# Tanh layer of a graph network: the split and transposition of the numbers per edge in the first half of a step, and `dots` with its own load

## The chip, the cores and the metric

The kernel runs on one core of a Trainium2 chip. The metric is the device time of one execution in microseconds (us). An engine is named as in the profile: PE (TensorE, with PEld for its weight loads), DVE (VectorE), ACT (ScalarE), POOL (GpSimd), SP (SyncE, which issues most of the loads).

## The reference, cut to what matters

Four layers of a graph network follow each other on 12500 nodes and 400000 edges sorted by target. Only the second, the Tanh layer, is touched:

```
xs = concat([x[edge_src, :8], x[edge_dst, :8]])                     # 16 numbers of an edge
xv = concat([x[edge_src, 8:], x[edge_dst, 8:]]).reshape(E, 16, 3)   # 16 vectors of an edge
y1, y2 = _sph(edge_vec)                                             # from the unit vector of the edge
h = sqrt(2) * relu(emb @ W1 / sqrt(10))
w = (h @ W2 / 4).reshape(E, 7, 16, 8)                               # seven 16 x 8 matrices per edge
s_out = PW_S * (einsum(xs, wa_s) + INV_SQRT3 * einsum(xv, y1, wb_s))
g_out = PW_S * (einsum(xs, wa_g) + INV_SQRT3 * einsum(xv, y1, wb_g))
v_out = PW_V * (INV_SQRT3 * einsum(xs, y1, wc) + INV_SQRT3 * einsum(xv, wd) + einsum(xv, y2, W3J121, we))
s_act, gates = TANH_GAIN * tanh(s_out), TANH_GAIN * tanh(g_out)
edge_ftr = concat([s_act, gates * v_out]) * norm                    # 32 numbers of an edge
return segment_sum(edge_ftr, edge_dst)
```

## The kernel before

The 400000 edges are cut into 625 groups of 640 (five tiles of 128 edges, one edge per partition). `window_pass_1` runs all engines as one pipeline over the groups: in a step `n` each engine's `step` works on up to seven groups, and `at(k)` is the group `n - k`. So a group passes through the layer in seven steps. Nothing is scheduled by a program: the order within `step` is the order on the engine, and an engine waits at semaphores in that order. `done` waits for the group itself, `free` for an older group that used the same buffer, `arrived` for loads.

The way of one group, with its place in the steps:

- Step 0: SP loads the indices `idx` and, among others, the node rows and the embedding; POOL gathers the source rows, one indirect DMA per tile, five to a group (`gather_rows`).
- Step 1: DVE makes the one-hot of the targets (`wg.one_hot`), PE multiplies it with the node rows (`wg.product`) and makes the hidden layer (`p_he`), ACT copies both kinds of rows into `x32` (numbers) and `v16` (vectors) and the hidden layer into `he`. SP loads `unit`, `weight` and `negrel` once `msg_ready` of an older group is there, which DVE's `along_products` gives. POOL multiplies `v16` with the unit vectors (`dots`).
- Step 2: DVE sums `dots` into `x32` (the reduction). The 32 numbers of an edge are split into three bf16 parts: ACT copies the high part, DVE subtracts (`rest`), ACT copies the middle part, DVE subtracts again (the low part). PE transposes all three parts into `p_xt`, ACT copies them out as `xt`. `p_xt` and `p_he` are the same PSUM space.
- Step 3: for each of five tiles PE expands `xt` (`expand`), DVE multiplies the result with the hidden layer (`tile_products`), PE contracts the product (`contract`) into `p_sgt`, ACT copies (`activate`).
- Step 4: PE turns the result back (`p_out`), ACT makes the tanh (`bent`) and copies `along`, DVE makes the gates, PE makes the vector weights (`vector_weights`).
- Step 5: DVE makes `gated`, the mix product, three vector products and along, PE sums the edges (`sum_edges`), DVE folds the sum (`fold`).
- Step 6: PE sums the quarters and DVE adds the window to the node's sum (`w.add_window`), whose address is loaded into a register first.

The lines that set who waits for whom around the change are these: on POOL, `dots` waits for `loaded_b` (three loads, `negrel` the last), for the two copies of rows, and for a tile product of an older group by `wait_count(pool, prod_ready, g.times(T, 4 - 2 * T))`; on PE the transposes stand last in a step, and the first expansion first, behind `done(pe, xt_ready, g)`; on SP the indices of the next group stand behind `unit`, `weight` and `negrel`, which wait for `msg_ready`.

Of the kernel before, what the change touches and what calls it, by code (L numbers as in the profile page):

```python
# [32 lines left out]
P = 128  # L33
# [1669 lines left out]
def window_pass_1(nc, a):  # L1703
# [9 lines left out]
    with ExitStack() as ctx:  # L1713
# [15 lines left out]
        unit = [sb(f"unit{s}", [P, T, 3]) for s in range(UNROLL)]  # L1729
        weight = [sb(f"weight{s}", [P, T]) for s in range(UNROLL)]  # L1730
# [13 lines left out]
        gated = sb("gated", [P, T, 8])  # L1744
# [11 lines left out]
        pick_b = sb("pick_b", [P, 4, P], BF16)  # L1756
        idx_in = [sem(f"idx_in{s}") for s in range(UNROLL)]
# [14 lines left out]
        def _(sp):  # L1772
# [5 lines left out]
            def step(at):  # L1778
                if g := at(0):
# [3 lines left out]
                    sp.dma_start(idx[s][:], pick(a["src"], k)).then_inc(idx_in[s], 16)  # L1783
                    free(sp, wg.rows_ready, g, UNROLL)
# [14 lines left out]
        def _(pool):  # L1799
# [9 lines left out]
            def step(at):  # L1809
# [20 lines left out]
        def _(dve):  # L1830
# [39 lines left out]
            def gates(g):  # L1870

                s2 = g.slot(2)
                done(dve, bent_ready, g)
# [4 lines left out]
            def gated_weights(g):  # L1878
# [4 lines left out]
                free(dve, msg_ready, g, 1)  # L1883
                vec.tensor_mul(gated[:], along[s2][:], gate[s2][:, :, 8:16]).then_inc(gated_ready, 1)
# [10 lines left out]
            def along_products(g):  # L1895
                s, to = g.slot(UNROLL), mix[g.slot(2)]
                done(dve, gated_ready, g)
                vec.tensor_mul(to[:, :, :, 17:SLOT].rearrange("p t w (k u) -> p t w k u", u=9)[:, :, :, :, 8], spread(gated[:], [P, T, 8, 3], 3),
# [11 lines left out]
            def step(at):  # L1910
                if g := at(5):
                    gated_weights(g)
                if g := at(1):
                    arrived(dve, loaded_a, g, LOADS_A)
                    wg.one_hot(dve, g)
                if g := at(3):
                    tile_products(g, 0)
                if g := at(5):
                    vector_products(g, 0, 1)
                if g := at(6):  # L1920
                    w.add_window(dve, g)
                if g := at(2):
                    done(dve, dots_ready, g)
                    free(dve, low_ready, g, 2)
                    vec.tensor_reduce(x32[g.slot(2)][:, :, 16:32], dots[g.slot(2)][:], AX.X, ALU.add).then_inc(q_ready, 1)
                if g := at(3):
                    tile_products(g, 1)
# [3 lines left out]
                if g := at(2):  # L1931
                    s2 = g.slot(2)
                    done(dve, high_ready, g)
                    free(dve, low_ready, g, 2)
                    vec.tensor_sub(rest[s2][:], x32[s2][:], xs[s2][:, :, 0, :]).then_inc(rest_ready, 1)
# [4 lines left out]
                if g := at(2):  # L1940
                    s2 = g.slot(2)
                    done(dve, mid_ready, g)
                    vec.tensor_sub(xs[s2][:, :, 2, :], rest[s2][:], xs[s2][:, :, 1, :]).then_inc(low_ready, 1)
# [10 lines left out]
        def _(act):  # L1954
# [6 lines left out]
            def step(at):  # L1961
                if g := at(4):
                    activate(g, 4, T)
                    arrived(act, loaded_b, g, LOADS_B)
                    w.one_hot(act, g, negrel[g.slot(UNROLL)])
                if g := at(2):
# [3 lines left out]
                    nc.scalar.copy(xs[s2][:, :, 0, :], x32[s2][:]).then_inc(high_ready, 1)  # L1970
                if g := at(4):
# [13 lines left out]
                if g := at(2):  # L1985
                    s2 = g.slot(2)
                    done(act, rest_ready, g)
                    nc.scalar.copy(xs[s2][:, :, 1, :], rest[s2][:]).then_inc(mid_ready, 1)
# [312 lines left out]
```

## Time and profile before

| | |
|---|---|
| time, median of 3 runs (lowest to highest) | 14783.98 us (14781.77 to 14784.81) |
| time of the profiled execution | 14780.48 us |
| its span | 14778.3 us |
| first and last `gated` of the Tanh layer, from the span's start | 4513.9 us, 9872.1 us |
| granted TensorE clock, 4490 to 9876 us | 0.99 |
| busy in that stretch of 5386 us: PE, DVE, ACT, POOL | 4721, 4965, 3146, 4034 us |
| one gather on POOL in the whole program: shortest, median, longest | 938, 944, 2165 ns |

Busy times of an engine add up its instructions without their overlaps; waits, register instructions and the issue of transfers are not in them. The layer takes 36% of the span.

### The profile page before, as it was taken

Reading aid. Unit: us, or ns where it says so; the run is one execution under the profiler, and the core shown is the slowest. Engines: PE = TensorE matmul, PEld = TensorE weight load, DVE = VectorE, ACT = ScalarE, POOL = GpSimd, SP = SyncE. Lnnn points to the kernel's source line nnn. Section 1 sums busy time; section 2 is a strip of 40 time slices with the busy share of each in tenths; the row PEclk is TensorE's granted clock in tenths of the full one; section 3 lists DMA queues with packets and bytes.
Section 4 is the critical chain, followed back from the end, with each engine's and each line's share of the span. In section 5 each row is a group of like instructions: output and inputs, shape, how many; then the busy total and the mean of one; then the engine's idle time right before and its main releaser. Section 6 shows DMA issues by size and latency. Waiting matters only on the chain. (4 is left out here: it accounts for less than half of the span.)

```text
span 14778.3 us, 442290 instructions
## 1 busy us (share of the span) xinstructions
PE 11784.9 (80%) x118719; PEld 8905.6 (60%) x119342; DVE 12013.9 (81%) x30815; ACT 7538.8 (51%) x23572; POOL 10735.3 (73%) x10550
## 2 busy tenths in 40 slices
PE   1555555555557888888888888887899999999999
PEld 1444444444445666666666666675677777777777
DVE  5777777777767999999999999986577777777776
ACT  0555555555544555555555555546644444444443
POOL 4777777777757777777777777747777777777775
PEclk8666666666668999999999999988899999999999
DMA  3555555555542222222222222217611111111111
GB/s 95 84 87 87 87 87 87 87 87 87 87 64 44 35 36 35 35 35 35 36 35 35 35 36 35 35 23 252 199 25 25 25 25 25 25 25 25 25 25 24
DMA packets 2705893, 840.25 MB, mean 57 GB/s; under 512 B 2232498, under 2 KB 2650073, under 8 KB 2704124
## 3 DMA queue, kind: packets, MB, share of 16 engines
q1 hardware_dynamic: 2212179, 616.76, 20.9%
q0 software_dynamic: 312320, 178.52, 9.6%
q10 hardware_dynamic: 181250, 43.25, 1.3%
q8 instruction: 66, 1.08, 0.0%
q14 instruction: 78, 0.64, 0.0%
HBM read 610.22 MB, written 226.58 MB: 57 GB/s over the span
## 5 line engine op out<-in xcount | busy, mean ns | idle before, releaser
L1401 POOL DMA_INDIRECT w_rows<-table,w_idx x9375 | 9630.9, 1027 | 2976.6 <-issue 2799.7
L1384 PE MATMUL w_p_deg<-w_hot_lo,w_hot_row 128*128 128x196 bf16 x6250 | 1802.0, 336 | 1562.5 <-DVE w_hot_lo L1329 1490.8
L1637 PE MATMUL w_p_w<-w_w,w_ht 128*128 128x256 f32 x12500 | 3033.3, 390 | 0.0
L1637 PEld LDWEIGHTS w_p_w<-w_w,w_ht 128*128 128x128 f32 x12500 | 2272.8, 190 | 404.3 <-issue 0.2
L1867 DVE TENSOR_TENSOR w_prod<-w_p_xe,w_he 128x512 f32<-128x512 f32 x3125 | 2128.9, 681 | 52.0 <-PE w_p_xe L2024 44.3
L1619 ACT ACTIVATE w_ht<-w_p_h 128x512 f32<-128x512 f32 x1875 | 851.1, 526 | 2270.6 <-PE w_p_h L1651 2270.6
L1358 ACT CAST w_counts<-w_p_count 128x784 uint8<-128x784 f32 x1875 | 1248.5, 706 | 1444.9 <-PE w_p_count L1385 1430.1
L1384 PEld LDWEIGHTS w_p_deg<-w_hot_lo,w_hot_row 128*128 128x128 bf16 x6250 | 833.7, 133 | 1690.8 <-issue 1598.8
L1385 PE MATMUL w_p_count<-w_hot_lo,w_hot_row 128*128 128x196 bf16 x6250 | 1814.5, 337 | 0.0
L2024 PE MATMUL w_p_xe<-w_xt,w_pick_b 128*128 128x128 bf16 x12500 | 1251.1, 223 | 565.5 <-ACT w_xt L2013 565.5
L1189 ACT ACTIVATE w_dist<-row_iota,w_negrel 128x32 f32<-128x32 f32 x6250 | 1459.2, 318 | 0.0
L2024 PEld LDWEIGHTS w_p_xe<-w_xt,w_pick_b 128*128 128x128 bf16 x12500 | 712.1, 98 | 1161.6 <-ACT w_xt L2013 486.8
L1959 ACT COPY w_sgt<-w_p_sgt 128x512 f32<-128x512 f32 x1250 | 532.7, 426 | 1680.8 <-PE w_p_sgt L2052 1666.5
L1329 DVE TENSOR_TENSOR w_hot_lo<-w_p_iota,w_pair 128x1960 bf16<-128x1960 f32 x625 | 1366.5, 2186 | 0.0
L2052 PE MATMUL w_p_sgt<-w_prod,w_wc 128*32 128x128 f32 x25000 | 1327.1, 284 | 1.5 <-DVE w_prod L1867 0.9
L1573 DVE TENSOR_TENSOR w_mix<-w_p_w,w_x 128x256 f32<-128x256 f32 x1875 | 706.6, 377 | 433.8 <-PE w_p_w L1637 343.4
L1893 DVE TENSOR_TENSOR w_mix<-w_mix,w_v 128x320 f32<-128x320 f32 x1875 | 1056.2, 590 | 0.1
L1578 DVE TENSOR_TENSOR w_mix<-w_p_w,w_sv 128x192 f32<-128x192 f32 x3125 | 983.5, 348 | 0.0
L1324 DVE TENSOR_TENSOR w_hot_row<-w_p_iota,w_pair 128x1280 bf16<-128x1280 f32 x625 | 924.2, 1479 | 0.0
L1147 ACT ACTIVATE w_dist<-row_iota,w_negrel 128x32 f32<-128x32 f32 x3125 | 730.5, 309 | 302.2 <-issue 275.0
L2075 PE MATMUL w_p_wv<-w_stack,w_sgt 128*128 128x64 f32 x6250 | 830.5, 280 | 46.6 <-ACT w_sgt L1959 0.4
L1385 PEld LDWEIGHTS w_p_count<-w_hot_lo,w_hot_row 128*128 128x128 bf16 x6250 | 837.9, 134 | 46.7
(225 smaller groups left out, 20574.3 us busy)
## 6 DMA issues: line engine op xcount, KB each, us to landing
counts<-w_counts SPq DMA_DIRECT2D x1250, 122.5 KB
d_small<-counts SPq DMA_DIRECT2D x388, 392.0 KB
w_rows<-table,w_idx POOLq DMA_INDIRECT x9375
w_rel_row<-rel_row SPq DMA_DIRECT2D x625, 120.0 KB
w_edge<-e SPq DMA_DIRECT2D x625, 80.0 KB
w_idx<-src SPq DMA_DIRECT2D x1875, 2.5 KB
w_negrel<-negrel SPq DMA_DIRECT2D x1875, 2.5 KB
w_nodes<-split SPq DMA_DIRECT2D x1875, 2.0 KB
```

Source lines behind the costliest of these rows:

```text
L1189: last = self.nc.scalar.activation(dist[:, t, :], self.a["row_iota"][:, 0:WIN], ACT.Abs, bias=negrel[:, t:t + 1])
L1329: vec.tensor_tensor(hot_lo[s2][:], spread(p_iota[:, P:], [P, PAIRS_G, SRC_LO], 1), spread(pair[s][:, :, 1], [P, PAIRS_G, SRC_LO], 2), ALU. ...
L1358: nc.scalar.copy(counts[s][:, 2 * b0:2 * b1, :].rearrange("q (b i) l -> q b (i l)", i=2), p_count[:, b0:b1, 0:2 * SRC_LO]).then_inc(count_ ...
L1384: nc.tensor.matmul(p_deg[:], hot_row[s2][:, b, :], hot_lo[s2][:, b, :], start=False, stop=False, skip_group_check=True)
L1385: last = nc.tensor.matmul(p_count[:, b // 2, b % 2 * SRC_LO:(b % 2 + 1) * SRC_LO], hot_row[s2][:, b, :], hot_lo[s2][:, b, :], start=True, ...
L1401: pool.indirect_dma_start(out=rows[:, t, :], out_offset=None, in_=table[0:N, :], in_offset=bass.IndirectOffsetOnAxis(ap=idx[:, t:t + 1], a ...
L1578: last = vec.tensor_mul(to[:, t, SCALAR:MIX].rearrange("p (k w u) -> p k w u", k=3, u=9)[:, :, :, 0:8], spread(pw[:, t - t0, 192:256].rear ...
L1637: last = nc.tensor.matmul(p_w[(g.base * len(BANKS) + bank) % WBANKS][:, (t - t0) * 256:(t - t0 + 1) * 256], ht[g.slot(UNROLL)][:, k, t * P ...
L1867: vec.tensor_mul(prod[b][:], p_xe[b][:].rearrange("p (i e) -> p i e", e=P), spread(he[g.slot(UNROLL)][:, t * P:(t + 1) * P], [P, 4, P], 1) ...
L1893: vec.tensor_mul(to[:, :, :, 17 + 9 * k:25 + 9 * k], to[:, :, :, 0:8], spread(v16[s][:, :, 0:8, k], [P, T, 8, 8], 2))
L2024: last = nc.tensor.matmul(p_xe[b][:, i * P:(i + 1) * P], pick_b[:, i, :], xt[g.slot(2)][:, t * P:(t + 1) * P], start=True, stop=True)
L2052: last = nc.tensor.matmul(p_sgt[QUAD * i:QUAD * (i + 1), t % 4 * P:(t % 4 + 1) * P], wc[:, i, :], prod[b][:, i, :], start=True, stop=True)
```

## The change

Five things are edited, all in `window_pass_1`.

1. The split and the transposes move to the first half of a step. On DVE the reduction of `dots` stands right behind the mix product, then the addition of the window, tile product 0, `rest`, the one-hot, a vector product, the low part, and only then tile product 1. On ACT both copies of the split follow each other, the copy of `xt` stands ahead of the one-hot of the window. On PE the transposes stand behind the product of the node rows; the hidden layer's matmuls, which use the same PSUM space, stand behind `vector_weights`.
2. `dots` no longer waits for a tile product, nor for `loaded_b`: the unit vectors are loaded a second time into tiles of their own, `ahead`, a step sooner.
3. `gated` is made a step sooner, between tile products 2 and 3, into two buffers.
4. The gates wait for `loaded_b`, since no other wait on DVE covers it now.
5. On ACT the copies of the source rows, of the gates' column and of the hidden layer change places.

```diff
@@ tiles and semaphores
+        ahead = [sb(f"ahead{s}", [P, T, 3]) for s in range(UNROLL)]
-        gated = sb("gated", [P, T, 8])
+        gated = [sb(f"gated{s}", [P, T, 8]) for s in range(2)]
+        ahead_in = [sem(f"ahead_in{s}") for s in range(UNROLL)]
@@ SP, at(0), behind the load of idx
+                    free(sp, dots_ready, g, UNROLL)
+                    sp.dma_start(ahead[s][:].rearrange("p t c -> p (t c)"), pick(a["unit"], k)).then_inc(ahead_in[s], 16)
@@ POOL, at(1)
-                    arrived(pool, loaded_b, g, LOADS_B)
+                    arrived(pool, ahead_in, g, 16)
                     done(pool, src_copied, g)
                     done(pool, dst_copied, g)
                     free(pool, q_ready, g, 2)
-                    wait_count(pool, prod_ready, g.times(T, 4 - 2 * T))
-                    nc.gpsimd.tensor_mul(dots[s2][:], v16[s][:], spread(unit[s][:], [P, T, MUL1, 3], 2)).then_inc(dots_ready, 1)
+                    nc.gpsimd.tensor_mul(dots[s2][:], v16[s][:], spread(ahead[s][:], [P, T, MUL1, 3], 2)).then_inc(dots_ready, 1)
@@ DVE, helpers
             def gates(g):
+                arrived(dve, loaded_b, g, LOADS_B)
...
-            def gated_weights(g):
+            def gated_part(g):
                 s2 = g.slot(2)
                 done(dve, along_ready, g)
                 done(dve, gate_ready, g)
-                free(dve, msg_ready, g, 1)
-                vec.tensor_mul(gated[:], along[s2][:], gate[s2][:, :, 8:16]).then_inc(gated_ready, 1)
+                free(dve, msg_ready, g, 2)
+                vec.tensor_mul(gated[s2][:], along[s2][:], gate[s2][:, :, 8:16]).then_inc(gated_ready, 1)
+            def gated_weights(g):
+                s2 = g.slot(2)
+                done(dve, gated_ready, g)
                 done(dve, wv_ready, g)
@@ DVE, step, as it is after
                 if g := at(5):
                     gated_weights(g)
+                if g := at(2):
+                    done(dve, dots_ready, g)
+                    free(dve, low_ready, g, 2)
+                    vec.tensor_reduce(x32[g.slot(2)][:, :, 16:32], dots[g.slot(2)][:], AX.X, ALU.add).then_inc(q_ready, 1)
+                if g := at(6):
+                    w.add_window(dve, g)
                 if g := at(3):
                     tile_products(g, 0)
+                if g := at(2):
+                    vec.tensor_sub(rest[s2][:], x32[s2][:], xs[s2][:, :, 0, :]).then_inc(rest_ready, 1)
+                if g := at(1):
+                    wg.one_hot(dve, g)
                 if g := at(5):
                     vector_products(g, 0, 1)
+                if g := at(2):
+                    vec.tensor_sub(xs[s2][:, :, 2, :], rest[s2][:], xs[s2][:, :, 1, :]).then_inc(low_ready, 1)
                 if g := at(3):
                     tile_products(g, 1)
                 if g := at(5):
                     vector_products(g, 1, 3)
                     along_products(g)
+                if g := at(4):
+                    gates(g)
                 if g := at(3):
                     tile_products(g, 2)
                 if g := at(4):
-                    gates(g)
+                    gated_part(g)
                 if g := at(3):
                     tile_products(g, 3)
@@ PE, step, as it is after, behind contract(g, 0) and expand(g, 2)
                 if g := at(1):
                     wg.product(pe, g)
+                if g := at(2):
+                    done(pe, low_ready, g)
+                    free(pe, xt_ready, g, 1)
+                    done(pe, he_ready, g)
+                    for e in range(T):
+                        last = nc.tensor.matmul(p_xt[:, e * P:(e + 1) * P], ...
                 if g := at(3):
                     contract(g, 1)
                     expand(g, 3)
                 if g := at(4):
                     vector_weights(g)
+                if g := at(1):
+                    free(pe, xt_ready, g, 1)
+                    free(pe, he_ready, g, 1)
+                    for c0, c1 in ((0, 512), (512, GE)):
+                        last = nc.tensor.matmul(p_he[:, c0:c1], ...
                 if g := at(5):
                     w.sum_edges(pe, g, lambda t: tile(g, t), lambda q: quarter(g, q))
```

Three places show how instructions moved. The names in the rows are the tiles above with `w_` ahead; line numbers of the changed kernel are up to 12 higher. The first place is DVE's queue at the beginning of a step. Before, from the mix product (L1887) to the reduction of `dots`:

```order
L1887 TENSOR_TENSOR w_mix<-w_p_wv,w_gate 128x40x16
L1691 TENSOR_SCALAR w_hot_t<-w_rel_row,node_iota 96x640
L1865 REGISTER_ALU
L1867 TENSOR_TENSOR w_prod<-w_p_xe,w_he 128x512
L1893 TENSOR_TENSOR w_mix<-w_mix,w_v 128x40x8
L1213 ISA
L1213 TENSOR_LOAD base_sb
L1213 ISA x2
L1217 ISA
L1217 TENSOR_TENSOR acc_t<-acc_t,w_p_low 96x32
L764 REGISTER_ALU
L1925 TENSOR_REDUCE w_x<-w_dots 128x5x16
```

After, from the reduction on, which now stands right behind the mix product:

```order
L1925 TENSOR_REDUCE w_x<-w_dots 128x5x16
L1213 ISA
L1213 TENSOR_LOAD base_sb
L1213 ISA x2
L1217 ISA
L1217 TENSOR_TENSOR acc_t<-acc_t,w_p_low 96x32
L1868 REGISTER_ALU
L1870 TENSOR_TENSOR w_prod<-w_p_xe,w_he 128x512
L1934 TENSOR_TENSOR w_rest<-w_x,w_xs 128x160
L1691 TENSOR_SCALAR w_hot_t<-w_rel_row,node_iota 96x640
L1902 TENSOR_TENSOR w_mix<-w_mix,w_v 128x40x8
L1943 TENSOR_TENSOR w_xs<-w_rest,w_xs 128x5x32
```

The reduction has moved ahead of the address load of the addition (L1213), the one-hot and tile product 0; `rest`, the one-hot, a vector product and the low part now stand in a row.

The second place is DVE's queue in the second half of the step. Before, from the second and third vector product to the fold (the COPY and its TENSOR_REDUCE):

```order
L1893 TENSOR_TENSOR w_mix<-w_mix,w_v 128x40x8 x2
L1898 TENSOR_TENSOR w_mix<-w_gated,w_unit 128x40x3
L1935 TENSOR_TENSOR w_rest<-w_x,w_xs 128x160
L1865 REGISTER_ALU
L1867 TENSOR_TENSOR w_prod<-w_p_xe,w_he 128x512
L1875 SCALAR_TENSOR_TENSOR w_gate<-w_bent,w_weight 128x80
L1943 TENSOR_TENSOR w_xs<-w_rest,w_xs 128x5x32
L1865 REGISTER_ALU
L1867 TENSOR_TENSOR w_prod<-w_p_xe,w_he 128x512
L1906 COPY w_held<-w_p_low 128x72
L1907 TENSOR_REDUCE w_held<-w_p_low 128x24
```

After, the same stretch:

```order
L1902 TENSOR_TENSOR w_mix<-w_mix,w_v 128x40x8 x2
L1907 TENSOR_TENSOR w_mix<-w_gated,w_unit 128x40x3
L1879 SCALAR_TENSOR_TENSOR w_gate<-w_bent,w_weight 128x80
L1868 REGISTER_ALU
L1870 TENSOR_TENSOR w_prod<-w_p_xe,w_he 128x512
L1888 TENSOR_TENSOR w_gated<-w_along,w_gate 128x40
L1868 REGISTER_ALU
L1870 TENSOR_TENSOR w_prod<-w_p_xe,w_he 128x512
L1915 COPY w_held<-w_p_low 128x72
L1916 TENSOR_REDUCE w_held<-w_p_low 128x24
L1868 REGISTER_ALU
```

`rest` and the low part have left it, the gates have moved ahead of tile product 2, and `gated` has come in.

The third place is PE's queue from the product of the node rows (`w_nodes`) to the end of the step. Before, with the hidden layer (`w_emb`) near the beginning and the transposes (`w_ident_b`) last:

```order
L1698 MATMUL w_p_low<-w_nodes,w_hot_t 128x32 x5
L2090 MATMUL w_p_he<-w_emb,w_w 128x512
L2090 MATMUL w_p_he<-w_emb,w_w 128x128
L2052 MATMUL w_p_sgt<-w_prod,w_wc 32x128 x4
L2024 MATMUL w_p_xe<-w_xt,w_pick_b 128x128 x4
L2034 MATMUL w_p_wv<-w_wv,w_he 128x128 x5
L1202 MATMUL w_p_low<-w_mix,w_hot 32x288 x4
L1205 MATMUL w_p_low<-w_mix,w_hot 32x72 x4
L2052 MATMUL w_p_sgt<-w_prod,w_wc 32x128 x4
L2024 MATMUL w_p_xe<-w_xt,w_pick_b 128x128 x4
L2052 MATMUL w_p_sgt<-w_prod,w_wc 32x128 x4
L2111 MATMUL w_p_he<-w_ident_b,w_xs 96x128 x5
```

After, from the same product to the sums of the edges (`w_mix`):

```order
L1698 MATMUL w_p_low<-w_nodes,w_hot_t 128x32 x5
L2102 MATMUL w_p_he<-w_ident_b,w_xs 96x128 x5
L2063 MATMUL w_p_sgt<-w_prod,w_wc 32x128 x4
L2035 MATMUL w_p_xe<-w_xt,w_pick_b 128x128 x4
L2045 MATMUL w_p_wv<-w_wv,w_he 128x128 x5
L2115 MATMUL w_p_he<-w_emb,w_w 128x512
L2115 MATMUL w_p_he<-w_emb,w_w 128x128
L1202 MATMUL w_p_low<-w_mix,w_hot 32x288 x4
L1205 MATMUL w_p_low<-w_mix,w_hot 32x72 x4
```

The transposes have moved from the end of the step to a place ahead of the second contraction; the hidden layer's matmuls have moved behind `vector_weights` (`w_wv`), right ahead of the sums.

## Rows read from the trace of the kernel before

**Rows 1.** Groups of DVE, 4600 to 9800: busy us, mean ns | idle before.
```profile
L1867 DVE TENSOR_TENSOR w_prod<-w_p_xe,w_he 128x512 f32<-128x512 f32 x3027 | 2061.9, 681 | 38.3 <-PE w_p_xe L2024 31.0 <-issue 0.2
L1893 DVE TENSOR_TENSOR w_mix<-w_mix,w_v 128x320 f32<-128x320 f32 x1815 | 1022.4, 590 | 0.0
L1887 DVE TENSOR_TENSOR w_mix<-w_p_wv,w_gate 128x640 f32<-128x640 f32 x606 | 492.1, 812 | 0.0
L1884 DVE TENSOR_TENSOR w_gated<-w_along,w_gate 128x40 f32<-128x40 f32 x606 | 328.1, 541 | 0.0
L1691 DVE TENSOR_SCALAR w_hot_t<-w_rel_row,node_iota 96x640 bf16<-96x640 bf16 x605 | 263.9, 436 | 0.0
L1925 DVE TENSOR_REDUCE w_x<-w_dots 128x80 f32<-128x240 f32 x605 | 235.6, 389 | 0.0
L1907 DVE TENSOR_REDUCE w_held<-w_p_low 128x24 f32<-128x216 f32 x606 | 226.1, 373 | 0.0
L1898 DVE TENSOR_TENSOR w_mix<-w_gated,w_unit 128x120 f32<-128x120 f32 x605 | 218.9, 362 | 0.0
L1943 DVE TENSOR_TENSOR w_xs<-w_rest,w_xs 128x160 bf16<-128x160 f32 x605 | 191.1, 316 | 0.0
L1935 DVE TENSOR_TENSOR w_rest<-w_x,w_xs 128x160 f32<-128x160 f32 x605 | 188.9, 312 | 0.0
L1906 DVE COPY w_held<-w_p_low 128x72 f32<-128x72 f32 x606 | 141.2, 233 | 350.5 <-PE w_p_low L1205 308.6 <-issue 41.3
L1875 DVE SCALAR_TENSOR_TENSOR w_gate<-w_bent,w_weight 128x80 f32<-128x80 f32 x605 | 138.6, 229 | 0.0
L1217 DVE TENSOR_TENSOR acc_t<-acc_t,w_p_low 96x32 f32 x605 | 105.9, 175 | 0.0
```

**Rows 2.** Groups of PE in the same stretch, the expansion.
```profile
L2024 PE MATMUL w_p_xe<-w_xt,w_pick_b 128*128 128x128 bf16 x12106 | 1209.6, 223 | 548.2 <-ACT w_xt L2013 548.2
```

**Rows 3.** Tile gated: ns min/median/max, first and last start.
```profile
L1884 DVE TENSOR_TENSOR w_gated<-w_along,w_gate x625: 189/598/1084, 4513.9 to 9872.1; 128x40 f32<-128x40 f32 x157
```

**Rows 4.** Groups of POOL in the same stretch, the product dots.
```profile
L1825 POOL TENSOR_TENSOR w_dots<-w_v,w_unit 128x240 f32<-128x240 f32 x606 | 390.8, 645 | 307.0 <-DMA w_negrel<-negrel 301.3
```

**Rows 5.** Timeline: start us, us, engine; a gather beside DVE's products.
```profile
7012.07 1.12 DVE L1893 TENSOR_TENSOR w_mix<-w_mix,w_v 128x320 f32<-128x320 f32 x2
...
7012.28 2.16 POOL L1401 DMA_INDIRECT w_rows<-table,w_idx  x1 [0.30 <-issue]
...
7013.09 0.38 DVE L1898 TENSOR_TENSOR w_mix<-w_gated,w_unit 128x120 f32<-128x120 f32 x1
...
7013.30 0.33 DVE L1935 TENSOR_TENSOR w_rest<-w_x,w_xs 128x160 f32<-128x160 f32 x1
```

**Rows 6.** Timeline: along, the index load, the gather that waited.
```profile
7021.92 0.35 DVE L1898 TENSOR_TENSOR w_mix<-w_gated,w_unit 128x120 f32<-128x120 f32 x1
...
7024.44 0.33 SPq L1783 DMA_DIRECT2D w_idx<-src  x1
...
7026.76 0.97 POOL L1401 DMA_INDIRECT w_rows<-table,w_idx  x1 [0.73 <-DMA w_idx<-src]
```

**Rows 7.** Timeline: from PE's contraction of tile 1 to the fold.
```profile
7013.00 0.22 PE L2090 MATMUL w_p_he<-w_emb,w_w 128*128 128x128 bf16 x1
...
7013.14 0.42 PE L2052 MATMUL w_p_sgt<-w_prod,w_wc 128*32 128x128 f32 x8
...
7015.00 0.69 PE L1202 MATMUL w_p_low<-w_mix,w_hot 128*32 128x288 f32 x8
...
7015.88 0.23 DVE L1906 COPY w_held<-w_p_low 128x72 f32<-128x72 f32 x1 [0.68 <-PE w_p_low L1205]
```

**Rows 8.** Waits of SyncE's queue, 4600 to 9800: us, times, longest.
```profile
SPq L1792 <- DVE w_mix L1898: 1161.4, 605, 3.6
```

**Rows 9.** Line of add_window's address load: ns min/median/max, first and last start.
```profile
L1213 DVEq TENSOR_LOAD <-base_sb x1250: 299/305/321, 4523.8 to 14710.6; - x179
...
L1213 DVEq SEQ_ASSERT  x1250: 23/23/39, 4524.4 to 14711.2; - x179
```

More of the change, by code:

```diff
@@ L1938, in step @@
                 if g := at(4):
-                    gates(g)
[L1940 to L1943, printed above, removed]
+                    gated_part(g)
                 if g := at(3):
@@ L1970, in step @@
                     nc.scalar.copy(xs[s2][:, :, 0, :], x32[s2][:]).then_inc(high_ready, 1)
+                    done(act, rest_ready, g)
+                    nc.scalar.copy(xs[s2][:, :, 1, :], rest[s2][:]).then_inc(mid_ready, 1)
                 if g := at(4):
@@ L1985, in step @@
                 if g := at(2):
-                    s2 = g.slot(2)
-                    done(act, rest_ready, g)
-                    nc.scalar.copy(xs[s2][:, :, 1, :], rest[s2][:]).then_inc(mid_ready, 1)
+                    done(act, xt_mm, g)
+                    wait_count(act, xe_ready, g.times(T, -T))
+                    nc.scalar.copy(xt[g.slot(2)][0:SPLIT * 32, :], p_xt[:, 0:GE]).then_inc(xt_ready, 1)
+                if g := at(4):
+                    arrived(act, loaded_b, g, LOADS_B)
+                    w.one_hot(act, g, negrel[g.slot(UNROLL)])
                 if g := at(1):
@@ L1996, in step @@
                     nc.scalar.copy(v16[s][:, :, 0:8, :].rearrange("p t u k -> p t (u k)"), rows[s][:, :, 8:32]).then_inc(src_copied, 1)
-                    done(act, he_mm, g)
-                    wait_count(act, prod_ready, g.times(T, T - T * UNROLL))
-                    free(act, wv_ready, g, UNROLL)
-                    nc.scalar.activation(he[s][:], p_he[:, 0:GE], ACT.Relu, scale=0.2 ** 0.5 / 4.0).then_inc(he_ready, 1)
                 if g := at(4):
@@ L2006, in step @@
                     nc.scalar.copy(mix[s2][:, :, :, 16], gate[s2][:, :, 0:8]).then_inc(gate_copied, 1)
+                if g := at(1):
+                    done(act, he_mm, g)
+                    wait_count(act, prod_ready, g.times(T, T - T * UNROLL))
+                    free(act, wv_ready, g, UNROLL)
+                    nc.scalar.activation(he[g.slot(UNROLL)][:], p_he[:, 0:GE], ACT.Relu, scale=0.2 ** 0.5 / 4.0).then_inc(he_ready, 1)
                 if g := at(3):
@@ L2009, in step @@
                     activate(g, 0, 4)
-                if g := at(2):
-                    done(act, xt_mm, g)
-                    wait_count(act, xe_ready, g.times(T, -T))
-                    nc.scalar.copy(xt[g.slot(2)][0:SPLIT * 32, :], p_xt[:, 0:GE]).then_inc(xt_ready, 1)
             pipeline(act, step)
@@ L2086, in step @@
                     wg.product(pe, g)
-                    free(pe, he_ready, g, 1)
-                    free(pe, xt_ready, g, 2)
-                    for c0, c1 in ((0, 512), (512, GE)):
-                        last = nc.tensor.matmul(p_he[:, c0:c1], hidden.weights[:], hidden.emb[s][:, c0:c1], start=True, stop=True)
-                    last.then_inc(he_mm, 1)
+                if g := at(2):
[3 more added lines that the diff above has]
+                    for e in range(T):
+                        last = nc.tensor.matmul(p_xt[:, e * P:(e + 1) * P], xs[g.slot(2)][:, e, :, :].rearrange("p s i -> p (s i)"),
+                                                ident_b[:], start=True, stop=True)
+                    last.then_inc(xt_mm, 1)
                 if g := at(3):
@@ L2096, in step @@
                     vector_weights(g)
+                if g := at(1):
+                    s = g.slot(UNROLL)
+                    free(pe, xt_ready, g, 1)
+                    free(pe, he_ready, g, 1)
+                    for c0, c1 in ((0, 512), (512, GE)):
+                        last = nc.tensor.matmul(p_he[:, c0:c1], hidden.weights[:], hidden.emb[s][:, c0:c1], start=True, stop=True)
+                    last.then_inc(he_mm, 1)
                 if g := at(5):
@@ L2105, in step @@
                     contract(g, 3)
-                if g := at(2):
-                    done(pe, low_ready, g)
-                    free(pe, xt_ready, g, 1)
-                    pe.wait_ge(he_ready, g.times(1, 2 if at(1) else 1))
-                    for e in range(T):
-                        last = nc.tensor.matmul(p_xt[:, e * P:(e + 1) * P], xs[g.slot(2)][:, e, :, :].rearrange("p s i -> p (s i)"),
-                                                ident_b[:], start=True, stop=True)
-                    last.then_inc(xt_mm, 1)
             pipeline(pe, step)
```

28 lines of the change are left out of this document (10 added, 18 removed).

## The prediction

> **What bounds the kernel now.** I read the groups of the Tanh layer first, in a stretch well inside it. The line of the first mix product ran 606 times in 5200 us [rows 1], so a step takes 8.58 us there; the layer has 625 steps, and nothing outside it is touched by the edit. VectorE's (DVE's) rows sum to 9.27 us a step, because each instruction starts some 0.08 us before the last one has ended, and it idles only 350.5 us (0.58 a step) before the fold and 38.3 us elsewhere [rows 1]. So DVE is nearly full, but it is not what sets the step: the fold waits for TensorE (PE), and PE in turn idles 548.2 us, 0.90 us a step, before its first expansion, every time until ScalarE (ACT) has copied `xt` [rows 2]. That is a closed ring: PE's transpose stands last in its step, ACT copies it, PE's next step can't begin until that is done, and everything behind it (contraction, `vector_weights`, the sums, the fold) is late by as much.
>
> Two smaller losses lie beside the ring. The product `gated` takes 189 ns at best, but 541 ns in the mean [rows 1, 3]: it collides with `dots` on GpSimd (POOL), also a product of SBUF operands. And POOL idles 301.3 us before `dots`, 0.5 us a step, until the load of `negrel` lands [rows 4].
>
> POOL needs a closer look, since it has little left. A gather alone takes 0.97 us and the next follows 0.30 later [rows 5, 6], so a quiet step is 5 x 0.97 + 4 x 0.30 + 0.65 for `dots` [rows 4] + about 0.2 around it (an estimate), 6.9 us. It is not quiet. In [rows 5] a gather starts at 7012.28, while DVE runs four products of SBUF operands without a gap (7012.07 to 7013.63); it ends at 7014.44, 0.81 after the last of them, and takes 2.16 us. I call such a run of DVE instructions a block, and take it that a gather which starts inside one ends 0.81 after the block's end.
>
> **The change, part by part.**
>
> *Transposes and their copy moved.* The ring is cut: `xt` is copied before the middle of the step, so the 0.90 us before the first expansion go. What is late next is the fold. I count from the start of `add_window`'s addition, with every DVE row's mean less 0.08 [rows 1]. The new order gives tile product 0 at 0.10, `rest` 0.70, one-hot 0.93, vector product 0 1.29, the low part 1.80 to 2.12, tile product 1 2.04 to 2.72, vector products 2.64 and 3.15, along 3.66 to 4.02, gates 3.94 to 4.17, tile product 2 4.09, `gated` (0.19) 4.69, tile product 3 4.80, and the fold from 5.40. PE contracts tile 1 at 2.77; from there to the first sum took 1.86 us (7013.14 to 7015.00), and from that to the fold 0.88 [rows 7]. The hidden layer's matmuls now lie between: the shorter of the two takes 0.22 [rows 7], I take 0.3. The fold starts at 2.77 + 1.86 + 0.3 + 0.88 = 5.81, a wait of 0.4. Behind it come tile product 4 at 6.25, the mix product 6.85, the reduction 7.58 and the next addition at 7.89. **If only DVE and PE counted, the step would be 7.9 us.** ACT's two copies of the split, if they take what DVE's products on the same tile take (0.31, [rows 1]), are there 0.3 us before their users: the high part at 0.4 against 0.70, the middle part at 1.4 against 1.80. So I cost ACT's new order at nothing; a late copy would move both blocks and the fold alike.
>
> *`dots` reads its own copy of `unit`.* The wait of 0.5 us for `negrel` goes [rows 4]; so does the collision, since `dots` now falls on DVE's products that read PSUM: 0.35 us of DVE a step, already taken above. The load costs SyncE (SP) one more issue, about 0.5 us with what is around it, and SP idles 1161.4 us, 1.9 a step, for along [rows 8]. It stands behind the indices, so it delays no gather. I cost it at nothing; without that cover it would push the index load of the step after.
>
> *The reduction of `dots` comes first in the step.* Before, the one-hot, a tile product, a vector product and the addition stood between the mix product and it (0.36 + 0.60 + 0.51 + 0.10, [rows 1]). So POOL must now deliver 1.6 us sooner in a step, and the addition's address load stands right behind the reduction on DVE's queue: the load takes 305 ns, and the check behind it starts 0.6 us after it [rows 9]. While the reduction waits, this load can't start. With the register and semaphore instructions around it I take 0.85 us from a late `dots` to the addition (at least 0.6 by the rows), where 0.31 would do if `dots` were early.
>
> *Blocks.* DVE's SBUF products used to stand in one long run and three short ones. Now there are two long ones: A from 0.70 to 2.12 and B from 2.64 to 4.17. Gathers start 1.27 apart, so each block usually catches one.
>
> **POOL's step after the change.** The indices of the next gathers go out behind along: along ended at 7022.27 and the gather that waited for them began at 7026.76 [rows 6], 4.5 us later (with an index load that was issued sooner, about 4.1). In the new order along ends at 4.02, so the first gather starts at 8.1 to 8.5 at the soonest, which is 0.2 to 0.6 in a following step after one of 7.9: just before A. Then gather 1 falls into A and ends at 2.12 + 0.81 = 2.93, gather 2 starts at 3.23 in B and ends at 4.98, gathers 3 and 4 end at 6.25 and 7.52, `dots` runs to 8.21, and the next addition comes at 8.21 + 0.85 = 9.06; with 0.6 in place of 0.85, 8.8. I take 8.9 for such a long step. After it the indices are long there: gather 0 starts some 0.15 behind `dots`, at 8.36, which is -0.70 in the next step, and gather 1 at 0.57, ahead of A. Gather 2 is caught by A (2.93), gather 3 by B (4.98), `dots` ends at 6.94, and 6.94 + 0.85 = 7.8 is inside 7.9: a short step. Then the indices are late again. **Long and short steps alternate: (8.9 + 7.9) / 2 = 8.4 us**, 0.18 below 8.58. Times 625 this is 113 us. The profiled execution took 14780.5 us (span 14778.3), 3.5 under the median of the three runs; 14780.5 - 113 = 14668, and I say 14670.
>
> **The rivals.**
>
> *POOL does not decide.* Then the step is 7.9 us and the time 14780.5 - 0.68 x 625 = 14355. For it speaks that `dots` loses its wait; against it, the 2.16 us in [rows 5]. A catch would have to last one instruction, at most 0.59 [rows 1]: two catches cost half of that each in the mean, 0.6 together, and POOL's 6.9 becomes 7.5, inside 7.9.
> The Trainium skill (SBUF — State Buffer, section SBUF: two separate sides) says that VectorE and GpSimd share a port pair which the one that starts first holds "for the whole instruction", so the other comes in at that instruction's end. By that rule the time would be this rival's 14355. This case's trace differs: the gather stayed out through four instructions.
>
> *POOL falls behind in every step (slower).* The short step hangs on gather 1 starting at 0.57 where A begins at 0.70. If it is 0.13 us later, it is caught, and each step is a long one: 8.8 to 9.0, or 14780.5 + 0.22 x 625 = 14918 to 14780.5 + 0.42 x 625 = 15043. Likewise where the indices come 0.1 us later than 0.6: gather 0 itself falls into A. For it speaks that both margins are near the error of these sums; against it, that a late addition pushes A back with it.
>
> *Nothing to measure.* POOL was full before, waits counted, and stays so: with a few long steps more than short ones (two in three: 8.57) the time stays at 14780.
>
> **How the numbers follow.** I give the alternation 0.45 (its own range 14590 to 14720, steps of 8.3 to 8.5), the 7.9 us step 0.20, the long steps 0.22, and no change 0.13. 0.2% is 30 us, about what a measurement of this kernel can tell from no change. Faster gets 0.45 + 0.20 and a little of the last case, 0.67; same 0.11; slower 0.22. A range from 14400 to 14930 takes in the alternation, no change, the near end of the slow case, and a step of 7.9 to which POOL adds a tenth; about 2 in 10 lie outside.
>
> **What would show it.** The 548.2 us of PE before the first expansion should fall to almost nothing, `gated` to about 0.19 us, and the 301.3 us before `dots` should go. The reduction, which waits for nothing now, should wait for `dots` in about every second step, and the idle time before the addition should show the address load. The fold should still wait some 0.3 to 0.4 us. Gathers of 1.5 to 2 us should stand twice in a step, beside A and B. I am wrong if the reduction never waits (7.9), if steps don't alternate, or if ACT's copies hold up `rest` or the low part.

## The result and the profile after

The changed kernel takes 14756.1 us (median of 20 runs, 14741.0 to 14770.3), the kernel before 14784.79 (20 runs, 14776.44 to 14799.37): a ratio of 0.9982, 95% interval 0.9976 to 0.9988. The change is a gain of 29 us, where 113 were forecast. The profiled execution spans 14748.7 us.

These are the groups of DVE in the profile of after, 4600 to 9800 us, that answer to [rows 1, 3]. The columns are the same.

```profile
L1870 DVE TENSOR_TENSOR w_prod<-w_p_xe,w_he 128x512 f32<-128x512 f32 x3043 | 2079.6, 683 | 3.2
L1691 DVE TENSOR_SCALAR w_hot_t<-w_rel_row,node_iota 96x640 bf16<-96x640 bf16 x608 | 257.6, 424 | 0.0
L1925 DVE TENSOR_REDUCE w_x<-w_dots 128x80 f32<-128x240 f32 x608 | 241.8, 398 | 68.1 <-POOL w_dots L1828 60.1
L1934 DVE TENSOR_TENSOR w_rest<-w_x,w_xs 128x160 f32<-128x160 f32 x608 | 192.9, 317 | 0.0
L1943 DVE TENSOR_TENSOR w_xs<-w_rest,w_xs 128x160 bf16<-128x160 f32 x608 | 190.9, 314 | 0.0
L1915 DVE COPY w_held<-w_p_low 128x72 f32<-128x72 f32 x609 | 141.8, 233 | 311.6 <-PE w_p_low L1205 311.6
L1888 DVE TENSOR_TENSOR w_gated<-w_along,w_gate 128x40 f32<-128x40 f32 x609 | 113.6, 187 | 0.0
L1217 DVE TENSOR_TENSOR acc_t<-acc_t,w_p_low 96x32 f32 x608 | 109.3, 180 | 150.8 <-issue 147.6
```

The reduction of `dots` (L1925) now waits for POOL, which it never did before, and the addition of the window (L1217) stands 150.8 us on "issue", the time of its address load. `gated` (L1888) is down to 187 ns. The fold (L1915) still waits for the sums, 0.51 us a step against 0.58.

The groups of PE and POOL over the same stretch answer to [rows 2, 4].

```profile
L2063 PE MATMUL w_p_sgt<-w_prod,w_wc 128*32 128x128 f32 x24336 | 1290.3, 284 | 309.1 <-ACT w_sgt L1970 182.4 <-DVE w_prod L1870 77.6 <-issue 0.3
L2035 PE MATMUL w_p_xe<-w_xt,w_pick_b 128*128 128x128 bf16 x12168 | 1217.9, 223 | 0.0
L2102 PE MATMUL w_p_he<-w_ident_b,w_xs 128*96 128x128 bf16 x3040 | 293.6, 229 | 116.8 <-DVE w_xs L1943 113.1
```

```profile
L1401 POOL DMA_INDIRECT w_rows<-table,w_idx x3042 | 3453.2, 1135 | 1335.6 <-issue 772.1 <-DMA w_idx<-src 495.8 <-ACT w_v L1995 54.3
L1828 POOL TENSOR_TENSOR w_dots<-w_v,w_ahead 128x240 f32<-128x240 f32 x609 | 396.7, 651 | 14.8 <-ACT w_v L2010 4.2
```

PE's contraction and POOL's gathers stood in the kernel before, over the same stretch, like this.

```profile
L2052 PE MATMUL w_p_sgt<-w_prod,w_wc 128*32 128x128 f32 x24216 | 1283.3, 284 | 0.0
L1401 POOL DMA_INDIRECT w_rows<-table,w_idx x3026 | 3528.5, 1166 | 974.9 <-issue 887.0 <-DMA w_idx<-src 87.1
```

PE's 548.2 us before the first expansion are gone (L2035: 0.0), and so are POOL's 301.3 before `dots` (14.8). In their place PE waits ahead of the contractions (309.1 against 0.0, for ACT's copy and DVE's tile product) and for DVE's late split (113.1 before the transposes), and POOL waits 495.8 for indices, against 87.1. SP's queue still waits for along, the wait behind which the index loads stand; the row answers to [rows 8].

```profile
SPq L1796 <- DVE w_mix L1907: 918.2, 609, 3.7
```

Where the new waits stand is seen in the timelines of POOL and of DVE over one short step (addition at 7084.58 to addition at 7092.58, 8.00 us) and the long one behind it (to 7101.52, 8.94 us).

```profile
7090.65 0.66 POOL L1828 TENSOR_TENSOR w_dots<-w_v,w_ahead 128x240 f32<-128x240 f32 x1
7093.03 0.98 POOL L1401 DMA_INDIRECT w_rows<-table,w_idx  x1 [1.72 <-DMA w_idx<-src]
7094.31 1.16 POOL L1401 DMA_INDIRECT w_rows<-table,w_idx  x1 [0.30 <-issue]
7095.77 1.65 POOL L1401 DMA_INDIRECT w_rows<-table,w_idx  x1 [0.30 <-issue]
7097.73 0.95 POOL L1401 DMA_INDIRECT w_rows<-table,w_idx  x1 [0.30 <-issue]
7098.98 0.94 POOL L1401 DMA_INDIRECT w_rows<-table,w_idx  x1 [0.30 <-issue]
7099.94 0.65 POOL L1828 TENSOR_TENSOR w_dots<-w_v,w_ahead 128x240 f32<-128x240 f32 x1
```

```profile
7084.58 0.18 DVE L1217 TENSOR_TENSOR acc_t<-acc_t,w_p_low 96x32 f32 x1 [0.56 <-issue]
7092.27 0.39 DVE L1925 TENSOR_REDUCE w_x<-w_dots 128x80 f32<-128x240 f32 x1
7092.58 0.17 DVE L1217 TENSOR_TENSOR acc_t<-acc_t,w_p_low 96x32 f32 x1
7094.32 0.32 DVE L1943 TENSOR_TENSOR w_xs<-w_rest,w_xs 128x160 bf16<-128x160 f32 x1
7095.15 1.10 DVE L1902 TENSOR_TENSOR w_mix<-w_mix,w_v 128x320 f32<-128x320 f32 x2
7096.38 0.23 DVE L1879 SCALAR_TENSOR_TENSOR w_gate<-w_bent,w_weight 128x80 f32<-128x80 f32 x1
7100.62 0.40 DVE L1925 TENSOR_REDUCE w_x<-w_dots 128x80 f32<-128x240 f32 x1 [0.38 <-POOL w_dots L1828]
7101.52 0.18 DVE L1217 TENSOR_TENSOR acc_t<-acc_t,w_p_low 96x32 f32 x1 [0.49 <-issue]
```

In the short step `dots` ends at 7091.31 and nothing waits for it. Then POOL stands 1.72 us for indices, and the first gather of the long step starts 0.45 after the addition. The second one starts inside block A, which ends with the low part at 7094.64, and ends at 7095.47, 0.83 later. The third starts inside block B, which ends with the gates at 7096.61, and ends at 7097.42, 0.81 later, after 1.65 us. So `dots` ends at 7100.59, the reduction has waited 0.38 for it, and the addition 0.49 more for its address load.

Counted from addition to addition between 4600 and 9600, 277 short steps (below 8.45 us) take 8.08 in the mean and 278 long ones 8.88. They alternate, but for 27 places where two of a kind follow each other. The other 29 (over 9.25) take 9.84; each stands behind a long step, where a short one would, and a short one follows it. The next fence is the windows view around such a step, the one that follows the long step above (the third figure from the right is the granted clock), and the one behind it PE's timeline there, with DVE's fold as its last line.

```profile
7101.00:7103.00 2.00, 1.63 (x22) 1.29 (x21) 1.51 (x5) 0.67 (x3) 1.67 (x2) 1.00 0.27 74
7103.00:7105.00 2.00, 1.55 (x22) 0.98 (x19) 2.00 (x6) 0.83 (x5) 1.41 (x2) 0.68 0.21 44
7105.00:7107.00 2.00, 2.00 (x19) 1.80 (x12) 2.00 (x6) 1.97 (x9) 1.70 (x2) 0.50 0.10 12
```

```profile
7102.44 0.43 PE L2063 MATMUL w_p_sgt<-w_prod,w_wc 128*32 128x128 f32 x8 [0.37 <-DVE w_prod L1870]
7103.91 0.77 PE L2102 MATMUL w_p_he<-w_ident_b,w_xs 128*96 128x128 bf16 x5 [0.45 <-DVE w_xs L1943]
7105.60 2.07 PE L2045 MATMUL w_p_wv<-w_wv,w_he 128*128 128x128 f32 x10
7108.76 0.23 DVE L1915 COPY w_held<-w_p_low 128x72 f32<-128x72 f32 x1 [1.63 <-PE w_p_low L1205]
```

Behind the long step PE stood idle for 0.37 and 0.45 us, 1.5 us apart. From the second of these waits on its clock is 0.50, the lower level (1.2 GHz), and the `vector_weights` products take 2.07 us where 1.33 is usual, so the fold is late: it waits 1.63 us. Such steps are not new: over the same stretch the kernel before has 19 of over 9.25 us, 9.76 in the mean, and the trace's clock record has 19 falls to 0.50 there against 37 in after.

### The profile page after: what moved, and what is told of

Read it like the earlier page. It is cut to its first block and busy times, and to the rows that moved or that the text cites. A ratio compares the mean times of both kernels' runs of the same rounds, so it can differ in the third digit from the quotient of the medians.

```text
span 14748.7 us, 443849 instructions
## 1 busy us (share of the span) xinstructions
PE 11906.1 (81%) x119342; PEld 8950.1 (61%) x119342; DVE 11908.6 (81%) x30815; ACT 7644.1 (52%) x23572; POOL 10537.6 (71%) x10550
## 5 line engine op out<-in xcount | busy, mean ns | idle before, releaser
L1401 POOL DMA_INDIRECT w_rows<-table,w_idx x9375 | 9527.3, 1016 | 3348.3 <-issue 2681.7
L2035 PE MATMUL w_p_xe<-w_xt,w_pick_b 128*128 128x128 bf16 x12500 | 1252.4, 223 | 0.0
L2035 PEld LDWEIGHTS w_p_xe<-w_xt,w_pick_b 128*128 128x128 bf16 x12500 | 712.4, 98 | 628.8 <-issue 628.1
L2063 PEld LDWEIGHTS w_p_sgt<-w_prod,w_wc 128*32 128x32 f32 x25000 | 529.3, 108 | 596.4 <-DVE w_prod L1870 424.3
L2045 PE MATMUL w_p_wv<-w_wv,w_he 128*128 128x128 f32 x6250 | 866.2, 287 | 0.5 <-ACT w_bent L1986 0.5
```

The costliest lines, as they stand in the source:

```text
L1401: pool.indirect_dma_start(out=rows[:, t, :], out_offset=None, in_=table[0:N, :], in_offset=bass.IndirectOffsetOnAxis(ap=idx[:, t:t + 1], a ...
L2035: last = nc.tensor.matmul(p_xe[b][:, i * P:(i + 1) * P], pick_b[:, i, :], xt[g.slot(2)][:, t * P:(t + 1) * P], start=True, stop=True)
L2063: last = nc.tensor.matmul(p_sgt[QUAD * i:QUAD * (i + 1), t % 4 * P:(t % 4 + 1) * P], wc[:, i, :], prod[b][:, i, :], start=True, stop=True)
```

## The experiments

Each time is compared with runs of the kernel before on the same chip. The mean step is counted from addition to addition as above, for idx_early and hot_ahead to 9400, before the layer runs out.

| kernel | us (median) | ratio to before, 95% interval | mean step, us |
|---|---|---|---|
| before | 14784.79 | 1 | 8.59 |
| after | 14756.1 | 0.9982 (0.9976 to 0.9988) | 8.55 |
| idx_early | 14400.2 | 0.9739 (0.9726 to 0.9752) | 7.98 |
| load_first | 14632.8 | 0.9897 (0.9882 to 0.9913) | 8.36 |
| load_mid | 14605.0 | 0.9879 (0.9864 to 0.9894) | 8.29 |
| both | 14602.2 | 0.9877 (0.9862 to 0.9892) | 8.30 |
| hot_ahead | 14315.8 | 0.9682 (0.9669 to 0.9695) | 7.84 |
| order_only | 14956.8 | 1.0115 (1.0099 to 1.0130) | 8.88 |
| dots_alone | 14792.6 | 1.0005 (0.9996 to 1.0014) | 8.60 |
| ring_idx_early | 14781.4 | 0.9997 (0.9988 to 1.0006) | 8.59 |
| fill | 14743.4 | 0.9973 (0.9962 to 0.9983) | 8.52 |
| fill_low | 14734.1 | 0.9964 (0.9951 to 0.9978) | 8.51 |

**Are late indices what makes every second step long?** On SP's queue the loads that wait for along stand ahead of the next index load. Here they stand one stage later, so the index load passes them.

```diff
@@ SP's step, the loads of unit, weight and negrel
-                if g := at(1):
+                if g := at(2):
```

> The changed kernel, with SyncE's loads of unit, weight and negrel issued a stage later, so that SyncE no longer waits for along ahead of the next index load. Theory (late indices make every second step long): the 495.8 us that GpSimd waits for indices go, long and short steps no longer alternate, and a step takes 7.95 to 8.15 us, about what the short steps take now, in place of 8.52; with 8.05 the time is 14756 - 0.47 x 625 = 14460 us (14400 to 14550). Rival (GpSimd's catches alone make the steps long, whenever the indices come): 8.4 to 8.5 a step, 14690 to 14750. Rival (VectorE and TensorE with their clock set the step, GpSimd only follows): the same as now, 14740 to 14770.

It takes 14400.2 us. These are the groups of POOL and of DVE's addition, 4600 to 9600.

```profile
L1401 POOL DMA_INDIRECT w_rows<-table,w_idx x3046 | 3580.9, 1176 | 839.1 <-issue 743.0 <-DVE w_x L1925 51.2 <-ACT w_v L1995 34.6
L1217 DVE TENSOR_TENSOR acc_t<-acc_t,w_p_low 96x32 f32 x615 | 108.3, 176 | 6.0 <-PE w_p_low L1210 0.8
```

No wait for indices is left, no step is longer than 8.3 us, and the address load is hidden (6.0 us, where after has 150.8). The time lies at the low end of the theory's range, and TensorE's clock does not fall in these steps, so the 356 us hold what its falls cost in after, too. The gathers are even slower in the mean (1176 ns against 1135), so it was not their catches alone but their late start that made long steps. Both rivals fall.

**What does the address load cost?** load_first issues it at the start of DVE's step, load_mid between the mix product and the reduction; `both` is load_first with the loads of idx_early.

```diff
@@ DVE's step in load_mid; in load_first the same two lines stand ahead of gated_weights
                     gated_weights(g)
+                if g := at(6):
+                    base = w.window_base(dve, g)
                 if g := at(2):
                     done(dve, dots_ready, g)
...
-                    w.add_window(dve, g)
+                    w.add_window(dve, g, base)
```

> The changed kernel, with the address load of add_window issued at the start of VectorE's step, ahead of the mix product, so that a late dots costs the reduction alone. Theory (GpSimd's ring through the indices sets the mean step): the 147.6 us of idle time before the addition go, but the long step's saving of 0.5 comes back in gather 1, which the block A then catches in every step: steps of 8.3 to 8.5 without the alternation, 14630 to 14750 us. Rival (the exposed load is a straight cost of 0.25 a step): 14756 - 0.25 x 625 = 14600 us (14570 to 14625).

> The changed kernel with the address load of add_window between the mix product and the reduction, where the mix product's 0.82 us cover it (in load_first it stood bare ahead of the mix product: 158.3 us of idle time in 598 steps, 0.26 a step). Theory (GpSimd's ring through late indices holds the step): the 0.26 come back only in part, since dots is still late in many steps: 8.2 to 8.36 a step, 14540 to 14640 us, and the idle time ahead of the reduction is longer than in load_first (41.1 us). Rival (the address load was all that made long steps long): as the version with the early indices, 8.0 a step, 14400 to 14430.

> The changed kernel with both of these edits, the late loads of unit, weight and negrel and the early address load. Theory: neither the indices nor the address load are left, and VectorE with TensorE sets the step at 7.85 to 8.05 us: 14756 - 0.57 x 625 = 14400 us (14340 to 14460). Rival (GpSimd's two catches still decide): 8.1 to 8.3, 14490 to 14620.

These are the groups of the mix product and of the reduction in `both`, and then of the reduction in load_mid.

```profile
L1899 DVE TENSOR_TENSOR w_mix<-w_p_wv,w_gate 128x640 f32<-128x640 f32 x602 | 496.6, 825 | 158.3 <-issue 116.9
L1930 DVE TENSOR_REDUCE w_x<-w_dots 128x80 f32<-128x240 f32 x602 | 236.7, 393 | 0.0
```

```profile
L1930 DVE TENSOR_REDUCE w_x<-w_dots 128x80 f32<-128x240 f32 x603 | 242.9, 403 | 170.5 <-POOL w_dots L1831 160.6
```

At the start of the step the load stands bare, 0.26 us a step (158.3 / 602): 0.61 in every fourth step, where it is the first thing behind the turn of the loop of four steps, and 0.14 to 0.17 in the other three. So `both` misses its forecast and is 202 us slower than idx_early, which needs no such move. Its time lies in the rival's range (14490 to 14620), but not for the rival's reason: the reduction never waits for `dots` (0.0). load_first (14632.8) lies at the low edge of its range and 8 us above its rival's; neither of the two had priced the bare load, so it does not decide between them. Behind the mix product the load is hidden: load_mid gains 151 us on after, and its reduction waits 160.6 us for `dots`, as expected. It still takes 0.31 us a step more than idx_early: late indices cost something even where the load is covered. Its first gather starts 0.37 us behind `dots` in the mean, and never sooner than 2.29 us after its index load was issued; in idx_early it starts after 0.16. So the load is worth 0.26 a step in after, the indices 0.57, and the two overlap; each figure also holds what the falls of the clock cost in after, since neither load_mid nor idx_early has any in these steps.

**Which part of the change does what?** dots_alone is the kernel before with the second edit alone (and the fourth, which it needs); ring_idx_early adds the later loads of idx_early to it; order_only is after without the second edit.

```diff
@@ dots_alone, against before (with the load of ahead in SP's step, as in the change)
-                    arrived(pool, loaded_b, g, LOADS_B)
+                    arrived(pool, ahead_in, g, 16)
-                    wait_count(pool, prod_ready, g.times(T, 4 - 2 * T))
-                    nc.gpsimd.tensor_mul(dots[s2][:], v16[s][:], spread(unit[s][:], [P, T, MUL1, 3], 2)).then_inc(dots_ready, 1)
+                    nc.gpsimd.tensor_mul(dots[s2][:], v16[s][:], spread(ahead[s][:], [P, T, MUL1, 3], 2)).then_inc(dots_ready, 1)
```

> The kernel before with the second part of the change alone: dots reads a copy of unit of its own and no longer waits for the fourth tile's product or for negrel. Theory (the ring of TensorE and ScalarE sets the step of before): 14770 to 14800 us, no change, with TensorE's 526 us ahead of its first expansion still there. Rival (the wait of 0.5 us a step for negrel, or the collision of gated, was part of the step): 8.2 to 8.3 a step, 14550 to 14600.

> The kernel before (its order of instructions on VectorE, ScalarE and TensorE), with the separate load of unit for dots and with the loads of unit, weight and negrel a stage later: GpSimd is freed of both its waits and the ring of TensorE and ScalarE is left. Theory (the ring sets the step of before): TensorE still idles about 0.9 us a step ahead of its first expansion, and the step is 8.3 to 8.58, since only the collision of gated can go: 14560 to 14785 us. Rival (GpSimd set the step of before too): 7.9 to 8.2 a step, 14360 to 14550.

> The changed kernel without its second part: dots reads unit again, and waits for the loads of unit, weight and negrel and for the fourth tile's product, as before. Theory: that load lands about 7 us into the step, so dots, which starts at 6.05 to 7.2 in the changed kernel, starts at 7.2 or later in every step, the reduction at the head of VectorE's step waits for it each time, and every step is a long one of 8.8 to 9.1 us: 14900 to 15090 us, slower than before. Rival (the gathers alone say when dots starts): as the changed kernel, 14740 to 14770.

The first fence is PE's first expansion in ring_idx_early, the second POOL's `dots` in order_only, both 4600 to 9600.

```profile
L2028 PE MATMUL w_p_xe<-w_xt,w_pick_b 128*128 128x128 bf16 x11644 | 1163.0, 223 | 526.4 <-ACT w_xt L2017 526.4
```

```profile
L1825 POOL TENSOR_TENSOR w_dots<-w_v,w_unit 128x240 f32<-128x240 f32 x563 | 360.8, 641 | 522.6 <-DVE w_prod L1867 463.9 <-DMA w_negrel<-negrel 57.2
```

With the old order nothing done for POOL moves the time, though `gated` falls to 285 ns in dots_alone: the ring of PE and ACT set the step of before, as [rows 2] were read. With the new order and the old `dots` every step is a long one, 8.88 us in the mean (523 take 8.83, 39 over 9.25). The wait, though, is for the fourth tile's product far more than for negrel, which the expectation had the other way round. Neither part of the change gains anything alone.

**What is left at 7.98?** hot_ahead is idx_early with the one-hot made a stage earlier, ahead of the fold.

```diff
-                if g := at(1):
-                    arrived(dve, loaded_a, g, LOADS_A)
-                    wg.one_hot(dve, g)
...
                     tile_products(g, 3)
+                if g := at(0):
+                    arrived(dve, loaded_a, g, LOADS_A)
+                    wg.one_hot(dve, g)
                 if g := at(5):
                     fold(g)
```

> The version with the early indices (14400 us), with VectorE's one-hot a stage earlier, between the fourth tile product and the fold, where VectorE idles 0.42 us a step. Theory (VectorE's own rows and the fold's wait set the 7.97 us step): block A gets 0.38 shorter, all behind it moves up, the one-hot lies where the wait was, and the step is 7.6 to 7.75, TensorE being busy for 7.54 of 7.97 us: 14170 to 14270 us. Rival (TensorE's order sets the fold, whatever VectorE does ahead of it): the wait ahead of the fold stays beside the one-hot and the time stays at 14390 to 14430.

```profile
L1915 DVE COPY w_held<-w_p_low 128x72 f32<-128x72 f32 x615 | 143.1, 233 | 171.0 <-PE w_p_low L1205 156.8
L1915 DVE COPY w_held<-w_p_low 128x72 f32<-128x72 f32 x615 | 143.3, 233 | 259.7 <-PE w_p_low L1205 259.7
```

14315.8 us, 3.2% below before and the fastest here, but between the two expectations. The fold's wait only fell from 0.42 (259.7 us in idx_early, the second line) to 0.28 us a step (171.0 / 615): the fold came 0.17 sooner, not 0.38, since PE holds it too.

**Does PE's idle time bring its clock down?** Spare matmuls are put into after, ahead of the fifth tile's contraction (fill, three) or ahead of the transposes (fill_low, four).

```diff
@@ fill_low, PE's step
-                    done(pe, low_ready, g)
                     free(pe, xt_ready, g, 1)
                     done(pe, he_ready, g)
+                    for i in range(4):
+                        nc.tensor.matmul(p_xt[:, 0:P], ident_b[:, 0:SPLIT * 32], ident_b[:], start=True, stop=True)
+                    done(pe, low_ready, g)
```

> The changed kernel with three spare matmuls on TensorE ahead of the fifth tile's contraction, where TensorE waits some 0.3 us for ScalarE in every step; they write columns that the transposes overwrite. 29 steps of 584 took 9.84 us, 1.76 more than a short step, with TensorE's granted clock at half in them. Theory (such a step follows on the idle time of TensorE summed over the long step before): with 0.2 us less of it a step, most of the 29 go, 14700 to 14735 us. Rival (only the two waits of 0.43 and 0.44 us in the middle of the long step count): the 29 stay, 14745 to 14765.

> The changed kernel with four spare matmuls on TensorE ahead of the transposes, inside the second of these two waits (0.44 us in a long step). Theory (that wait brings the clock down): the slow-clock steps go, worth 51 us in 584 steps, but the spare matmuls delay the transposes of the short steps by 0.1 to 0.2 us: 14700 to 14770 us, with hardly a step over 9.25 us. Rival (TensorE's clock falls for another reason): the slow-clock steps stay, and the time is 14760 to 14820.

The windows view over 4700 to 9600, of after, of fill and of fill_low; the first figure behind the comma is PE's busy time, the third from the right the granted clock.

```profile
4700.00:9600.00 4900.00, 4460.96 (x63061) 3190.37 (x63059) 4396.35 (x10893) 2983.82 (x10893) 3626.26 (x3440) 0.98 0.20 36
```

```profile
4700.00:9600.00 4900.00, 4566.27 (x64992) 3277.59 (x64992) 4415.88 (x10930) 2993.96 (x10928) 3618.99 (x3452) 0.99 0.21 37
```

```profile
4700.00:9600.00 4900.00, 4541.84 (x65658) 3282.01 (x65651) 4437.66 (x10942) 3007.29 (x10940) 3639.48 (x3456) 1.00 0.21 37
```

fill leaves 30 steps over 9.25 us, as its rival said, and 31 falls of the clock; its time of 14743.4 lies just below that rival's range. fill_low leaves 1 such step of 586 and 2 falls, and its clock is 1.00, although fill's PE is the busier: filling PE's wait ahead of the transposes takes away nearly all the falls, filling the other one few. That wait is not enough alone: load_mid waits 75.0 us there, up to 0.4 at a time, but never over 0.2 for the first tile product, and its clock never falls. fill_low gains 22 us; its short steps grow to 8.12, which takes back a part of the 51 us, and with the 29 steps gone there are more long ones (293 in place of 278).

## Why the prediction was wrong

- **The ring is cut** was right. PE's wait before the first expansion went to 0.0, `gated` to 187 ns, the wait for negrel with it; ring_idx_early and dots_alone, where POOL is freed and the time stays, show that the ring set the step of before and POOL's waits did not.
- **DVE's and PE's own sum** was right: the fold was put at 5.81 and the next addition at 7.89. In idx_early, where POOL decides nothing, the fold starts at 5.81 in the mean and the step takes 7.98. The rival "POOL does not decide" priced such a kernel at 14355; idx_early takes 14400. After, however, is not that kernel: the 1.72 us wait for indices and the alternation are in its trace, and idx_early removes both together with 356 us.
- **Blocks** held up in part. The gathers in the rows above end 0.83 and 0.81 after their block, but that is the latest end and not the rule: of 1196 gathers that start in a block between 4600 and 9600, 548 end 0.80 to 0.84 after it, 558 end 0.3 to 0.7 after it and 90 before it is over. So two gathers of 1.5 us or more, forecast for every step, stand in only 52 of the 278 long ones; most have one. For the rival of one instruction the Trainium skill (SBUF — State Buffer, section SBUF: two separate sides) was cited, by which the port pair is held for the whole instruction. This trace differs from it where a gather stays out longer than that, as the one of 1.65 us does, which starts beside a vector product and ends 0.81 after the gates.
- **The long step** was put at 8.9 and takes 8.88, though by two errors that cancel. `dots` ends at 7.86 in the mean, not 8.21, with gathers that leave their blocks sooner than 0.81, and from there to the addition it takes 1.01, not 0.85.
- **"Long and short steps alternate: (8.9 + 7.9) / 2 = 8.4 us" is the step that failed**, in its second term. The alternation is there, but a short step takes 8.08, and in 29 of the 306 places of a short step stands one of 9.84, for which no price was set. Against 7.9 the 277 cost 277 x 0.18 = 50 us and the 29 cost 29 x 1.94 = 56 us in 584 steps, while the long ones give back 6; that is 0.17 us a step. Since a short step follows each of the 29, there are only 278 long ones, and the forecast's own two lengths would then give 8.38; with the 0.17 that is the measured 8.55. What is left of the gain is 8.59 - 8.55 = 0.04 us a step, 25 us in 625 steps, where 29 were measured. The 8.59 of the kernel before holds 19 slow-clock steps, while the 8.4 held none. Of the 0.18 of a short step 0.08 is what DVE and PE need anyway (7.98 in idx_early). In the remaining 0.10 the first tile product starts 0.06 later behind the addition than in idx_early, and the one-hot takes 443 ns in place of 406. The 0.06 stand only behind an addition that had stood idle for its address load (0.44 us ahead of a short step, 0.02 ahead of a long one, where the product is as early as in idx_early); why was not tried.
- **ACT's copies** never held up `rest` or the low part, as forecast: DVE has no idle time ahead of either. The wait for `dots` is shorter than forecast, 0.23 us in a long step where 8.21 - 7.58 = 0.63 follow from its sum, because `dots` ends sooner. Most of what a late `dots` costs is the address load behind it: 150.8 us of idle time against 68.1 for the reduction.

The rival "POOL behind in every step" (14918 to 15043) is what the order gives without the separate load of `unit`: 14956.8. The alternation's own range was off by some 10 us: by its 8.58, steps of 8.3 to 8.5 are 14605 to 14730, not 14590 to 14720, which changes nothing above.

## What to carry to other kernels

When a ring is cut, the step falls to the next ring, and that one may run through a queue on which little waited before (87.1 us for the index loads): here they stood behind loads that wait for a late product, and moving three loads by one stage was worth twelve times the change itself. A step that sums two alternating lengths must be priced with both, and with what the longer one does to TensorE's clock. A register load is hidden only while the engine is still at work on what stands ahead of it: behind a reduction that waited it cost 0.51 us, at the start of a step 0.14 to 0.61, behind the mix product of 0.82 nothing.

## What the runs showed of the hardware that was not expected

In the step shown above the granted TensorE clock fell to 0.50 in the second of two waits of 0.37 and 0.45 us, in a layer whose PE is busy 91% of the time (4460.96 of 4900 us). It fell 37 times in 584 steps, 29 of them in the steps over 9.25 us and 8 in steps of 8.69 to 8.92; 16 of the falls come within 1.4 us of the addition, before the second wait of their step. Spare matmuls in that second wait left 2 falls, while filling a wait of 0.3 us elsewhere in the step left 31. Which of the long steps lead to a fall stays open.
